# The projection onto random features: three half-precision products in place of one in single precision

## The chip, the cores and the metric

The kernel runs on one core of a Trainium2 chip. The metric is the device time of one execution in microseconds (us). The kernel before was timed in three runs; the median is 825.49 us, the lowest 822.68, the highest 827.31.

## What is computed

One decoder layer over x of shape (4, 512, 512): attention with random features, then a gated layer with dynamic integer quantization, then a gated feed-forward whose weights are looked up in a table of 16 values. The change touches the first part alone:

```python
q = (h @ Wq.T + bq)          # 16 heads of 32
k = (h @ Wk.T + bk)          # 8 heads of 32
q = q * cos + rotate_half(q) * sin        # the same for k
x = x / max(norm(x), 1e-6)                # per head
p = einsum('...d,ed->...e', x, R)         # R: 16 x 32, random
feats = concat([sin(p), cos(p)]) / sqrt(32)
kv  = einsum('bhsf,bhsd->bsfd', feats_k, v)     # summed over the heads
out = einsum('bhsf,bsfd->bhsd', feats_q, kv) @ Wo.T + bo
x = x + out
```

The rest of the layer is `x + quantized_gated(layernorm(x), side, ctx)` and `x + ffn(layernorm(x))` with `ffn(u) = (silu(u @ G.T) * (u @ U.T)) @ D.T`, where G, U (1376 x 512) and D (512 x 1376) are `lut[index]`.

## The kernel before, in words

The four batches go one after the other through four kinds of streams of steps. Streams A, B, C, D prepare a batch (layer norm, transposition, projection to q, k, v, rotation, normalization); m, n, o, p attend (random features, scores, mixing, output projection); w, x, y, z are the quantized layer; f, g, h, i the feed-forward. Stream e decodes the lookup-table weights in 33 chunks. A chunk is nine letters: one compaction of indices (ScalarE, from a loaded buffer), four groups of comparisons (`onehot`, VectorE, and TensorE's matmuls on them), two evictions (`weight`, ScalarE) and two further groups of matmuls (`second`). The feed-forward of a batch can't start before all chunks are decoded.

The order of the work is written out by hand in one string, `MERGE` (L51): each letter takes the next step of its stream. Every engine, and SyncE which issues the loads and stores, runs through the same string and does in order what the step asks of it; semaphores hold the engines together. So a step that has to wait holds up all that is behind it on its engine.

A tile is 128 tokens of a batch (four tiles). The steps of a tile around the change: `qkv` (TensorE, L943 to L948) multiplies by high and low half-precision parts, three products for each; `product` (L884) writes such a triple. `evict` (ScalarE, L603) squares and copies the result to `sq` (the same memory as `qT`), `q` and `vtok`, after the projection of the tile before it (`turn_ready`). `length` (VectorE L753, L755, then GpSimd L512) forms the inverse norms. `turned` multiplies by cosine (VectorE L758) and by sine (GpSimd L520). `rot` (VectorE, L760 to L769) adds, multiplies by the norm and transposes in blocks into `qT`. `proj` (TensorE, L949 to L956) adds a quarter turn for the cosine half by a half-precision matmul (L954) and multiplies `qT` by `rc_sb`, the matrix R over 2 pi, in single precision (L955), in two column pieces of 512 and 256. `whole` (ScalarE L614), `part` (VectorE L772) and `sine` (ScalarE L617) make the features; `score`, `masked`, `mix`, `o_high`, `o_low` follow, and after four tiles `wo` and `x1`.

Two loads of the quantized layer are named in the prediction: `ctxT`, issued behind the last `w_copy` of the first round (L455) and read by `peak_w` (L795), and x1, issued behind the last `x_copy` (L458) and read by `x2` (L853).

Of the kernel before, what the change touches and what calls it, by code (L numbers as in the profile page):

```python
# [8 lines left out]
F16 = mybir.dt.float16  # L9
# [42 lines left out]
    "AAweeAeeeeAeAAAAAAAeeeAAeAeeewAeeeeAAeeeAAmmAeeeeeeemmAmAmmmmwAAmeemeeAeemAmAeememmeemmAAmmeAeeeemeeeeeeeeeemm"  # L52
    "eeeAmmeeeemeAmeeeeeeeeeeeemeAeeeememmeeeeemeeeeeemeemeemememeeemememmmemmeeeemweeeeeeeweweeeweeeeeeeeeeBwwwwBB"
    "eewweeBewwBBBBBeBeeweeweeeeBeeeeBeeBeweeeweeBBwBewwBeneeBwwneeeeeeewwwwneeeeeewweeeeeeeeeweewneeeeeeeewwwwenee"
    "eeeeeeBBnwwwwwwwenwwnwwBnBneeeewneweBeeeeeeeeeeBewBennnwwnwwwwnBeBneeeeewneewweeeeeeeeeweneeeeneeeeweeBweeeeee"
    "wweeeeeewewBwnwwewwnBewewwnnewneeeeennweexeBneeeeeneneeeneeewneeeeneenwweeeeneenewwwenewwwwwnnnxnwwwwnnnwwwxwf"
    "xxxfffxfxfxxffxCCxfxfCfffCfCCCCCCfCxxCxfffCCffxCfxxfCCofffxooCxfoCxxfxxxxfoxofxxxoxfxxfxCxxxoCffxxxxfxxCffxxox"
    "xxxoxxoooCxxxxxfCxfofoxoffoxfoCxCxfCfoCoxCfoxfoCxffffooxfxfxxxxoxyCfffofxxoxfxfxffxxxofoooxxxofooxoxoxfoxxfoxf"
    "fxxoxfoxxofooyoyyfyfxyffyDyfyffyyyfyDfDyyDyDDyDDDDDyffDfDyyDDfffDyDggggygypgypyyypgypyypgyDDgpyypyyggpyygpDgyD"
    "gDgppgygDDyypypgyyggggpgypyyDgyygyypDpDypyyyyyygpDgpDggyggypggpgyyggggppygggygygyypggyggDyypygggpygpDpgypgyygp"  # L60
    "gpgggggpyyyyyygpgppgggggpypyyyzpygpypgygpyygpgygypyygggggzggyzzggzgzzzzhhhzzzzzzhzhhhhhzhhzhhhzhhhhhhzhzhzhhzh"
    "zhzhhhzzhzzhzzhzhzzzhhzhzhhhzzzhzzzhhhhzzzzzhzzhhzhzhhzzzzzhhhhhzzhhzhhhzzhhzhzzzhzzhhzzhzzhhzzzzzzhzzhzhzzzzh"
    "hhhzhhhzzzzzhzzzhzhhiiiiiiiiiiiiiiiiiiiiiiiiiiiiiiiiiiiiiiiiiiiiiiiiiiiiiiiiiiiiiiiiiiiiiiiiiiiiiiiiiii")


def prepare_steps(b):
    for kind in ("stats", "shift", "norm"):
        yield kind, b, 0
    if b == 0:
        yield "weights", 0, 0  # L70
        yield "weights", 0, 1
    for k in range(KD):
        yield "xT", b, k
        yield "xsplit", b, k
    for m in range(TILES):
        for kind in ("qkv", "evict", "length", "turned", "rot"):
            yield kind, b, m
# [89 lines left out]
def decoder_kernel(nc, xperm, xnat, side, sideT, ctx_w, ctxT, wqkv, bqkv, wo, bo, rmat, lut, gidx, uidx, didx,  # L167
                   cosN, sinN, mask, ident, rowsel, quarter, out):
    with ExitStack() as ctx:
        def sb(name, shape, dt):  # L170
            return ctx.enter_context(nc.sbuf_tensor(name, shape, dt))
# [20 lines left out]
        rc_sb = sb("rc_sb", [P, P], F32)  # L192
        quarter_h = sb("quarter_h", [P, P], F16)
# [46 lines left out]
        sq = qT  # L240

# [9 lines left out]
        def quant_buffers(home):  # L251
# [62 lines left out]
            sem("qn_ready"), sem("qT_ready"), sem("qcos_ready"), sem("qsin_ready"), sem("rot_ready"))  # L314
        turn_ready, whole_ready, part_ready, feat_ready = (
# [219 lines left out]
        def _(act):  # L535
# [31 lines left out]
            def step(kind, b, m):  # L567
# [35 lines left out]
                elif kind == "evict":  # L603
# [7 lines left out]
                    nc.scalar.activation(vtok, v_psum, ACT.Copy, scale=1.0 / WSCALE).then_inc(v_ready, 1)  # L611
                elif kind == "whole":
# [52 lines left out]
        def _(dve):  # L665
# [3 lines left out]
            def constants():  # L669
# [5 lines left out]
                V.tensor_copy(quarter_h[0:1, :], quarter_sb).then_inc(setup_v, 1)  # L675

# [33 lines left out]
            def step(kind, b, m):  # L710
# [45 lines left out]
                elif kind == "turned":  # L756
                    dve.wait_ge(q_ready, n)
                    V.tensor_tensor(heads(qcos), heads(q), cos_sb[:, m, :].unsqueeze(1).broadcast_to([P, HQK, DH]),  # L758
                                    ALU.mult).then_inc(qcos_ready, 1)
                elif kind == "rot":  # L760
# [8 lines left out]
                    V.transpose(qT, qcos).then_inc(qT_ready, 1)  # L769
                elif kind == "part":  # L770
# [110 lines left out]
        def _(pe):  # L881
# [15 lines left out]
            def step(kind, b, m):  # L897
# [235 lines left out]
```

## Time and profile before

| | us |
|---|---|
| median of three runs | 825.49 |
| the profiled execution | 821.43 |
| its span on the core | 819.6 |
| TensorE busy | 751.3 |
| VectorE busy | 491.7 |
| ScalarE busy | 328.1 |
| GpSimd busy | 179.2 |

The profile is one execution of the program. Its span runs from the first to the last instruction; 1.8 us of the execution's time lie around it. Busy is the time in which an engine ran an instruction. Matmuls overlap in a pipeline, so the duration of one (0.38 us for 512 half-precision columns) is longer than the distance at which they follow each other.

### The profile page before, as it was taken

Reading aid. Unit: us, or ns where it says so; the run is one execution under the profiler, and the core shown is the slowest. Engines: PE = TensorE matmul, PEld = TensorE weight load, DVE = VectorE, ACT = ScalarE, POOL = GpSimd, SP = SyncE. Lnnn points to the kernel's source line nnn. Section 1 sums busy time; section 2 is a strip of 40 time slices with the busy share of each in tenths; the row PEclk is TensorE's granted clock in tenths of the full one; section 3 lists DMA queues with packets and bytes.
Section 4 is the critical chain, followed back from the end, with each engine's and each line's share of the span. In section 5 each row is a group of like instructions: output and inputs, shape, how many; then the busy total and the mean of one; then the engine's idle time right before and its main releaser. Section 6 shows DMA issues by size and latency. Waiting matters only on the chain.

```text
span 819.6 us, 13208 instructions
## 1 busy us (share of the span) xinstructions
PE 751.3 (92%) x5472; PEld 376.9 (46%) x5472; DVE 491.7 (60%) x915; ACT 328.1 (40%) x514; POOL 179.2 (22%) x123
## 2 busy tenths in 40 slices
PE   1879889889898799999999999999999999999988
PEld 0434343435344355455554545455544555444443
DVE  4747866897688785786775754765633746421111
ACT  3544774858459445243441233343212333112200
POOL 1063300031132002434320033441101212002210
PEclk9899999999999899999999999999999999999999
DMA  9533243523225143111108311101234010400011
GB/s 284 165 83 86 68 102 111 172 63 104 80 63 145 43 142 124 58 43 36 58 10 282 111 31 40 40 14 53 90 90 128 1 52 31 150 26 1 1 45 59
DMA packets 71067, 67.34 MB, mean 82 GB/s; under 512 B 22682, under 2 KB 47771, under 8 KB 71007
## 3 DMA queue, kind: packets, MB, share of 16 engines
q1 hardware_dynamic: 71006, 66.49, 26.7%
q8 instruction: 43, 0.70, 0.3%
q14 instruction: 18, 0.14, 0.1%
HBM read 51.80 MB, written 14.68 MB: 81 GB/s over the span
## 4 chain that ended last, share of the span: by engine, by line
PE 64%; DVE 10%; issue 9%; ACT 6%; DMA 6%; POOL 4%; SPq 1%; POOLq 0%; DVEq 0%; ACTq 0%
PE cb L889 32%; PE fb L889 14%; DVE dec L736 3%; POOL rn L512 2%; PE qb L1009 2%; PE qb L1027 2%; PE cb L922 2%; PE cb L910 2%; PE fb L955 2%; DMA xa<-xperm 2%; PE fb L962 1%; PE fb L971 1%; ACT onehot_src L581 1%; PE qb L994 1%; DMA hT<-x_dram 1%
## 5 line engine op out<-in xcount | busy, mean ns | idle before, releaser
L512 POOL TENSOR_TENSOR rn<-rn,mhalf 128x24 f32<-128x24 f32 x16 | 72.0, 4502 | 187.0 <-DVE rn L755 187.0
L889 PE MATMUL cb<-down,hT 128*128 128x512 f16 (+1 forms) x462 | 103.0, 379 | 2.7 <-POOL hT L528 2.7
L910 PE MATMUL cb<-dec 128*128 128x512 f16 x264 | 71.2, 396 | 30.3 <-DVE dec L736 28.4
L736 DVE TENSOR_SCALAR dec<-onehot_src 128x1024 f16<-128x1024 f16 x264 | 93.6, 426 | 8.1 <-PE cb L922 5.1
L889 PE MATMUL cb<-x3T,gate_h 128*128 128x512 f16 (+1 forms) x312 | 92.8, 379 | 2.8 <-DVE x3T L864 1.9
L889 PE MATMUL cb<-x3T,up_h 128*128 128x512 f16 (+1 forms) x312 | 92.9, 379 | 0.0
L528 POOL TENSOR_TENSOR hT<-sil,hT 128x512 f16<-128x512 f32 (+1 forms) x44 | 52.1, 1184 | 180.6 <-ACT hT L565 180.6
L889 PE MATMUL fb<-wqkv_h,xnT 128*128 128x512 f16 x256 | 83.9, 390 | 0.0
L889 PEld LDWEIGHTS cb<-down,hT 128*128 128x128 f16 (+1 forms) x462 | 45.0, 98 | 55.3 <-POOL hT L528 3.2
L922 PE MATMUL cb<-dec 128*128 128x512 f16 x264 | 66.8, 394 | 0.5 <-ACT down L593 0.5
L869 DVE TENSOR_TENSOR sil<-sil,cb 128x512 f32<-128x512 f32 (+1 forms) x39 | 26.7, 685 | 60.6 <-PE cb L889 60.5
L565 ACT ACTIVATE hT<-sil 128x512 f16<-128x512 f32 (+1 forms) x44 | 27.6, 627 | 86.1 <-DVE sil L869 86.1
L889 PE MATMUL cb<-x3T,up_l 128*128 128x512 f16 (+1 forms) x156 | 59.1, 379 | 0.0
L889 PE MATMUL cb<-x3T,gate_l 128*128 128x512 f16 (+1 forms) x156 | 59.1, 379 | 0.0
L910 PEld LDWEIGHTS cb<-dec 128*128 128x128 f16 x264 | 22.4, 99 | 68.4 <-DVE dec L736 35.8
L889 PE MATMUL fb<-wqkv_l,xnT 128*128 128x512 f16 x128 | 49.8, 389 | 0.0
L889 PEld LDWEIGHTS cb<-x3T,gate_h 128*128 128x128 f16 (+1 forms) x312 | 31.1, 100 | 35.0 <-DVE x3T L864 2.1
L889 PEld LDWEIGHTS cb<-x3T,up_h 128*128 128x128 f16 (+1 forms) x312 | 30.8, 100 | 32.4 <-DVE sil L869 0.2
L490 POOL TENSOR_TENSOR rstdq<-rstdq,mhalf 128x4 f32<-128x4 f32 x8 | 8.4, 1045 | 154.3 <-DVE rstdq L703 154.3
L656 ACT ACTIVATE sil<-cb 128x512 f32<-128x512 f32 (+1 forms) x39 | 23.1, 592 | 47.4 <-PE cb L889 42.6
L922 PEld LDWEIGHTS cb<-dec 128*128 128x128 f16 x264 | 26.6, 102 | 33.1 <-issue 5.3
L889 PE MATMUL fb<-wo_h,region 128*128 128x512 f16 x128 | 40.7, 379 | 0.0
(161 smaller groups left out, 1214.2 us busy)
## 6 DMA issues: line engine op xcount, KB each, us to landing
sil<-gidx SPq DMA_DIRECT2D x20, 256.0 KB, 3.9
dec<-uidx SPq DMA_DIRECT2D x20, 256.0 KB, 3.9
xa<-xperm SPq DMA_DIRECT2D x16, 256.0 KB, 4.5
xa<-xnat SPq DMA_DIRECT2D x4, 1024.0 KB, 5.0
x_dram<-xa SPq DMA_DIRECT2D x16, 256.0 KB, 3.6
sil<-x_dram SPq DMA_DIRECT2D x16, 256.0 KB, 2.8
out<-sil SPq DMA_DIRECT2D x16, 256.0 KB, 2.0
dec<-sideT SPq DMA_DIRECT2D x3, 1024.0 KB, 6.8
```

What stands on the lines that cost most here:

```text
L512: nc.gpsimd.tensor_tensor(rn[:], rn[:], mhalf[:], ALU.pow).then_inc(rn_ready, 1)
L528: nc.gpsimd.tensor_tensor(hT[0:M, 1, m, :], sil[0:M, m % 2, :], hT[0:M, 0, m, :], ALU.subtract).then_inc(h_lo, 1)
L565: nc.scalar.activation(hT[0:M, 0, u, :], sil[0:M, u % 2, :], ACT.Copy).then_inc(h_hi, 1)
L656: nc.scalar.activation(sil[0:M, m % 2, :], ffn_bank(b, 2 * m)[0:M], ACT.Silu, scale=1.0 / WSCALE).then_inc(silu_ready, 1)
L736: last = V.tensor_scalar(onehots[:, g % RING, v, :], onehot_src[:, b % 2, :], float(2 * (2 * m + v)), None, ALU.is_equal)
L869: V.tensor_tensor(sil[0:M, m % 2, :], sil[0:M, m % 2, :], ffn_bank(b, 2 * m + 1)[0:M], ALU.mult).then_inc(h_ready, 1)
L889: last = T.matmul(dst, a, b, start=start and n == 1, stop=stop and n == total)
L910: last = T.matmul(cb[:, 0, :], table[:, 2 * m + v, :], onehots[:, g % RING, v, 0:DEC], start=m + v == 0, stop=2 * m + v == PAIRS - 1)
L922: last = T.matmul(cb[:, 1, :], table[:, n, :], onehots[:, g % RING, v, DEC:2 * DEC], start=n == 0, stop=n == PAIRS - 1)
L955: last = T.matmul(turn_psum[:, lo:hi], rc_sb[:], qT[:, lo:hi], start=False, stop=True)
L1009: last = T.transpose(qb[:, i, P * t:P * t + P], quant[b].operands[r][i][:, t, P * k:P * k + P], id32[:])
L1027: last = T.matmul(qb[:, (t + 1) % 2, :], x_cols, quant[b].intsT[r][1][k], start=(k == 0), stop=(k == kd - 1))
```

## The change

The projection takes high and low half-precision parts of `qT` and of the matrix, and three products (high by high, high by low, low by high) where one single-precision product stood. Two steps are added to each tile's preparation: `q_high`, a copy to half precision on ScalarE, and `q_low`, a subtraction on VectorE. Their results lie in the memory of `qcos`, so `turned` waits for the previous projection. The matrix is split once, at the start. The string `MERGE` has 32 letters more and is another order throughout. In it `q_high` and `q_low` follow `rot` directly in all 16 tiles.

```diff
 MERGE = (
-    "AAweeAeeeeAeAAAAAAAeeeAAeAeeewAeeeeAAeeeAAmmAeeeeeeemmAmAmmmmwAAmeemeeAeemAmAeememmeemmAAmmeAeeeemeeeeeeeeeemm"
-    "eeeAmmeeeemeAmeeeeeeeeeeeemeAeeeememmeeeeemeeeeeemeemeemememeeemememmmemmeeeemweeeeeeeweweeeweeeeeeeeeeBwwwwBB"
...
+    "AAAeAAeAAAAAAwAAAeeAeeeeeAeAAAAeeAAmeemeeAeemememmemmAmAAAAmAemeeeeAeemmmemmAmemAAAAmeeemeememeAeeeeeeAememeee"
+    "memmeeeeeeeeAeeeeeAAAeemeeeeeemmmeeeememmemeeemmeeeeemeeeeeeeeemmeeeemwmweeemmeeeeeeemeeweeeweeweeeeweeeeeeBwe"
...
-        for kind in ("qkv", "evict", "length", "turned", "rot"):
+        for kind in ("qkv", "evict", "length", "turned", "rot", "q_high", "q_low"):
...
+        rc_h = sb("rc_h", [P, P], F16)
+        rc_l = sb("rc_l", [P, P], F16)
...
+        qT_h, qT_l = (qcos.bitcast(F16)[:, NQK * a:NQK * a + NQK] for a in range(2))
...
+                elif kind == "q_high":
+                    act.wait_ge(qT_ready, n)
+                    nc.scalar.activation(qT_h, qT, ACT.Copy).then_inc(qT_hi, 1)
...
+                dve.wait_ge(setup_v, 2)
+                V.tensor_copy(rc_h[:], rc_sb[:]).then_inc(rc_ready, 1)
+                dve.wait_ge(rc_ready, 1)
+                V.tensor_tensor(rc_l[:], rc_sb[:], rc_h[:], ALU.subtract).then_inc(rc_ready, 1)
...
                 elif kind == "turned":
                     dve.wait_ge(q_ready, n)
+                    if n > 1:
+                        dve.wait_ge(turn_ready, n - 1)
...
+                elif kind == "q_low":
+                    dve.wait_ge(qT_hi, n)
+                    V.tensor_tensor(qT_l, qT, qT_h, ALU.subtract).then_inc(qT_lo, 1)
...
                 elif kind == "proj":
-                    pe.wait_ge(qT_ready, n)
+                    pe.wait_ge(qT_lo, n)
+                    if n == 1:
+                        pe.wait_ge(rc_ready, 2)
                     if m:
                         pe.wait_ge(o_lo, n - 1)
                     for lo, hi in ((0, 512), (512, NQK)):
                         T.matmul(turn_psum[:, lo:hi], quarter_h[:], ones2[:, 0:1].broadcast_to([P, hi - lo]), start=True, stop=False)
-                        last = T.matmul(turn_psum[:, lo:hi], rc_sb[:], qT[:, lo:hi], start=False, stop=True)
+                        last = product(turn_psum[:, lo:hi], [(rc_h[:], rc_l[:], qT_h[:, lo:hi], qT_l[:, lo:hi])], start=False)
```

## Rows read from the trace of the kernel before

**Rows 1.** The page, busy time, share of the span and instructions of each engine
```profile
PE 751.3 (92%) x5472; PEld 376.9 (46%) x5472; DVE 491.7 (60%) x915; ACT 328.1 (40%) x514; POOL 179.2 (22%) x123
```
**Rows 2.** Stages: length; busy us of PE, PEld, DVE, ACT, POOL; PEclk, DMA share, GB/s
```profile
52.00:82.00 30.00, 26.72 (x356) 13.65 (x355) 20.12 (x37) 14.80 (x23) 13.47 (x6) 1.00 0.32 89
82.00:134.00 52.00, 46.03 (x432) 20.38 (x431) 37.47 (x79) 31.85 (x45) 6.36 (x3) 0.97 0.36 92
134.00:202.00 68.00, 59.94 (x357) 29.48 (x356) 57.30 (x136) 52.32 (x79) 10.29 (x7) 1.00 0.40 109
202.00:210.00 8.00, 5.42 (x85) 2.80 (x84) 3.78 (x6) 1.92 (x5) 6.50 (x3) 0.97 0.43 134
210.00:218.00 8.00, 8.00 (x31) 3.49 (x30) 7.00 (x14) 2.75 (x5) 0.00 (x0) 0.81 0.46 131
...
266.00:274.00 8.00, 3.13 (x69) 1.60 (x70) 4.43 (x12) 1.56 (x2) 0.00 (x0) 0.81 0.36 125
274.00:282.00 8.00, 8.00 (x28) 3.37 (x27) 6.06 (x12) 4.16 (x6) 0.00 (x0) 0.76 0.00 0
...
309.00:727.00 418.00, 411.39 (x3000) 216.32 (x3000) 251.28 (x419) 133.55 (x226) 105.04 (x71) 1.00 0.22 71
```
**Rows 3.** Waits of TensorE to 310 us: total us, times, longest
```profile
PE cb L910 <- DVE dec L736: 28.4, 11, 14.8
```
**Rows 4.** TensorE's timeline at a projection: start, us, line, tiles, shape, idle before
```profile
50.31 0.39 PE L954 MATMUL fb<-ones,quarter_h 128*128 128x512 f16 x1 [2.93 <-DVE region L769]
50.53 1.02 PE L955 MATMUL fb<-region,rc_sb 128*128 128x512 f32 x2
51.39 0.27 PE L954 MATMUL fb<-ones,quarter_h 128*128 128x256 f16 x1
51.50 0.60 PE L955 MATMUL fb<-region,rc_sb 128*128 128x256 f32 x2
51.94 0.38 PE L910 MATMUL cb<-dec 128*128 128x512 f16 x1
```
**Rows 5.** Groups by line and shape: count, busy us, mean ns, idle before
```profile
L565 ACT ACTIVATE hT<-sil 128x512 f16<-128x512 f32 x40 | 25.1, 628 | 80.4 <-DVE sil L869 80.4
L593 ACT ACTIVATE down<-cb 64x512 f16<-64x512 f32 x42 | 24.8, 592 | 21.4 <-PE cb L910 16.9 <-PE cb L922 3.5
L763 DVE TENSOR_TENSOR region<-region 128x768 f32<-128x768 f32 x16 | 15.2, 953 | 14.8 <-POOL region L520 14.7
L617 ACT ACTIVATE region<-region 128x768 f32<-128x768 f32 x16 | 13.5, 841 | 6.1 <-DVE region L772 6.1
```
**Rows 6.** Line L758: durations in ns, least, median, most
```profile
L758 DVE TENSOR_TENSOR region<-region,cos_sb x16: 945/952/1797, 40.3 to 558.3; 128x768 f32<-128x768 f32 x16
```
**Rows 7.** Timeline from 45 to 100 us: one tile's chain
```profile
52.14 0.81 ACT L614 ACTIVATE region<-fb 128x768 f32<-128x768 f32 x1 [7.95 <-PE fb L955]
52.84 0.81 ACT L607 ACTIVATE region<-fb 128x768 f32<-128x768 f32 x1
...
55.09 4.81 POOL L512 TENSOR_TENSOR rn<-rn,mhalf 128x24 f32<-128x24 f32 x1 [7.91 <-DVE rn L755]
...
59.86 1.97 POOL L520 TENSOR_TENSOR region<-region,sin_sb 128x384 f32<-128x384 f32 x2
...
61.86 0.96 DVE L763 TENSOR_TENSOR region<-region 128x768 f32<-128x768 f32 x1 [0.90 <-POOL region L520]
...
63.92 0.98 DVE L769 STREAM_TRANSPOSE region<-region 128x768 f32<-128x768 f32 x1
...
67.67 0.80 ACT L607 ACTIVATE region<-fb 128x768 f32<-128x768 f32 x1
```
**Rows 8.** Timeline from 0 to 45 us: the second compaction
```profile
18.31 1.15 ACT L581 ACTIVATE onehot_src<-dec,parity 128x1024 f16<-128x1024 uint16 x1 [3.50 <-DMA dec<-uidx]
```
**Rows 9.** VectorE's timeline from 80 to 310 us: two waits for loads
```profile
207.49 1.22 DVE L795 TENSOR_REDUCE small<-hT 128x2 f32<-128x1024 f32 x1 [3.74 <-DMA hT<-ctxT]
...
269.83 0.69 DVE L853 TENSOR_TENSOR hT<-hT 128x512 f32<-128x512 f32 x1 [3.54 <-DMA hT<-x_dram]
```

More of the change, by code:

```diff
@@ L51 @@
 MERGE = (
-    "AAweeAeeeeAeAAAAAAAeeeAAeAeeewAeeeeAAeeeAAmmAeeeeeeemmAmAmmmmwAAmeemeeAeemAmAeememmeemmAAmmeAeeeemeeeeeeeeeemm"
-    "eeeAmmeeeemeAmeeeeeeeeeeeemeAeeeememmeeeeemeeeeeemeemeemememeeemememmmemmeeeemweeeeeeeweweeeweeeeeeeeeeBwwwwBB"
-    "eewweeBewwBBBBBeBeeweeweeeeBeeeeBeeBeweeeweeBBwBewwBeneeBwwneeeeeeewwwwneeeeeewweeeeeeeeeweewneeeeeeeewwwwenee"
-    "eeeeeeBBnwwwwwwwenwwnwwBnBneeeewneweBeeeeeeeeeeBewBennnwwnwwwwnBeBneeeeewneewweeeeeeeeeweneeeeneeeeweeBweeeeee"
-    "wweeeeeewewBwnwwewwnBewewwnnewneeeeennweexeBneeeeeneneeeneeewneeeeneenwweeeeneenewwwenewwwwwnnnxnwwwwnnnwwwxwf"
@@ L57 @@
[L57 to L61, printed above, removed]
@@ L62 @@
-    "zhzhhhzzhzzhzzhzhzzzhhzhzhhhzzzhzzzhhhhzzzzzhzzhhzhzhhzzzzzhhhhhzzhhzhhhzzhhzhzzzhzzhhzzhzzhhzzzzzzhzzhzhzzzzh"
-    "hhhzhhhzzzzzhzzzhzhhiiiiiiiiiiiiiiiiiiiiiiiiiiiiiiiiiiiiiiiiiiiiiiiiiiiiiiiiiiiiiiiiiiiiiiiiiiiiiiiiiii")
+    "AAAeAAeAAAAAAwAAAeeAeeeeeAeAAAAeeAAmeemeeAeemememmemmAmAAAAmAemeeeeAeemmmemmAmemAAAAmeeemeememeAeeeeeeAememeee"
+    "memmeeeeeeeeAeeeeeAAAeemeeeeeemmmeeeememmemeeemmeeeeemeeeeeeeeemmeeeemwmweeemmeeeeeeemeeweeeweeweeeeweeeeeeBwe"
+    "wweeeeBeBweeeeeeweweeeeeeeeeweeBeeewBBBBBwBBeeeweeBBeeeeewBwewBeBBBBeewwnewenwBeeneeweenweweweeeBneenwewwwwnwB"
@@ new lines @@
+    "nwenwwBBBBneeeeBeBnwBenewwnwwewwnewwwnwBBBBewnweennwnewweweeeeeewneeeeeeeweeeeeweeeBneeeeneeBeewwnwnwwneneneee"
+    "eeeeeeewewwweeeeewwweewBeeeeeewBBBewweeeneeewewneeeeeweeeennweeeeneeeeeeeeexnwewneeweenwweeeenneeeweewewwnewnw"
+    "enwwnwwxxnwwwnnxfffxxffffCxfxCCxfxffffxxxxCCxCfCCCxCfCxffxCfCxCfCfxffxCCCCfxxffffffxfxxxoxxooxCxfCxxxoxoxofxxf"
+    "CxxxxxxxfxooCCCoxCxxxoffxxxxxoffxxoxfxfxffffCfxxfxoCfffxCfoxxxxxfoxxxoxfoxxxoCCCCxxxoxoxxxfxffxCfoCfoxfffffffx"
+    "fofofxxxooCfxxCCCffooyooffxxoofxoofoooyyooooofofoyfyyfffDyyDyyDfffyDDDyyyDgyDDDDggyggyggyyyyDgggDggDygDyygyggy"
@@ new lines @@
+    "DDDygyDgggggggDypyygyDgyygygyggpyDyygypygyyygygDDDyyypgggygyyppgyggppyggyypypgpyygypgpygyygDyDypgDgyyypDgggDDD"
+    "pggygggpggyggypyypyypyyyygppyDggyygygyygyppgyDyDDggpgpypgDDDggyypyyppgyyppzpgpgppgzppppyppppgzzzgzggzzzhzhzzzh"
+    "hhzhhhzzhhhhzhhhzhhhhhzzhhhhhhzzzhzzhzzhhhhzzzzhhhhzzzzhhzzzhhzhhzzzhzzzzhzzhhzhhzhzzzzzzhzhhhhzhzzhhhhzzhhhhz"
+    "zzzhzzhzzzhzhhzzzzhhhhzzzhzzzzzzzzhhhhhhzzhzzzzhzzhhiiiiiiiiiiiiiiiiiiiiiiiiiiiiiiiiiiiiiiiiiiiiiiiiiiiiiiiiii"
+    "iiiiiiiiiiiiiiiiiiiiiiiii")
@@ L314, in decoder_kernel @@
             sem("qn_ready"), sem("qT_ready"), sem("qcos_ready"), sem("qsin_ready"), sem("rot_ready"))
+        qT_hi, qT_lo, rc_ready = sem("qT_hi"), sem("qT_lo"), sem("rc_ready")
         turn_ready, whole_ready, part_ready, feat_ready = (
```

## The prediction

> **What bounds the kernel now.** I read the page's busy shares first [rows 1], then a table of the span cut into stages [rows 2], then what TensorE waited for, and last the timelines of single stages. TensorE is busy 751 of 819.6 us, but that is an average over two different halves. From 309 us on, where the feed-forward matmuls fill every gap, it is busy 411 of 418 us at a granted clock of 1.00: there the time is TensorE's work and nothing else. Before 309 us the lookup-table weights are decoded (33 chunks, each 8 VectorE comparisons, 16 matmuls, 5 ScalarE instructions) while batches 0 and 1 go through attention, and nothing is saturated for long: between 134 and 202 us VectorE is busy 57.3 of 68 us and TensorE 59.9 [rows 2]; TensorE's largest wait of that half is for VectorE's comparisons [rows 3]. So the change has to be priced twice: by TensorE's work after 309 us, and by latency and VectorE's time before.
>
> **What it removes.** The projection of a tile is a broadcast matmul and a single-precision one, for 512 and for 256 columns. In the timeline the first single-precision pair starts at 50.53 and the next instruction at 51.39, the second pair at 51.50 and the next at 51.94 [rows 4]: 0.86 + 0.44 = 1.30 us. A half-precision matmul of 512 columns holds the array 0.22 us (50.31 to 50.53), one of 256 columns 0.11 us (51.39 to 51.50). Three of each are 0.98 us. That is 0.32 us less a tile, 5.1 us over 16 tiles. The eight tiles of batches 2 and 3 lie after 309 us, so 2.6 us come off in full there; the added steps of these tiles have VectorE at 251 of 418 us and ScalarE at 134 to lie beside [rows 2], and the feed-forward covers their latency. If that cover fails for a tile, it costs the 1.7 us worked out below. I take -2.6, bounds -4 and +2.
>
> **What it adds to each tile.** q_high is a ScalarE copy of 128x768 from SBUF to half precision. The nearest rows are the sine, 128x768 in SBUF, 0.84 us, and the high half of h, 128x512 from single to half precision, 0.63 us [rows 5]: 0.85. q_low is a VectorE subtraction over 128x768; the sum L763 of that size took 0.95 [rows 5]. Bound above: L758, the same size, ran from 0.945 to 1.797 us [rows 6], and its long ones lie beside GpSimd's products. The Trainium skill, GPSIMD Engine Reference, "1. Specifications", says that GpSimd's SBUF interfaces are shared with VectorE and contended by instructions with two SBUF inputs; q_low is one, and by that rule the eight tiles before 309 us would pay 0.85 us more each, 6.8 us, and the sum below would be +4.2 in place of -2.6. The trace bears the rule out for L758 alone. GpSimd's work on this tile is over when q_low starts, so I keep 0.95 and use 1.8 for the upper bound. Two hand-offs cost about 0.1 us each. Between transposition and projection the tile gains 0.85 + 0.95 + 0.2 - 0.32 = 1.7 us (bounds 1.4 and 2.5). The two low parts of the matrix are two VectorE instructions on 128x128, once, under half a microsecond beside the weight loads. The new wait of "turned" on the previous projection costs nothing: q itself is written by ScalarE only after that projection.
>
> **The order is new too.** The string of steps was written afresh, so moved work counts more than the edit. I walked both strings by counting decode letters (9 to a chunk) ahead of marked steps.
>
> *Batch 0, to 134 us.* The first tiles form a chain: eviction at 52.84, sum of squares, GpSimd's power of 4.81 us, its two products, three VectorE steps, projection, next eviction at 67.67 [rows 7], 14.8 us a tile. The change adds 1.7, but in the new string the next eviction stands ahead of the rounding copy L614, not behind it (52.14 to 52.84): -0.7. So +1.0 a tile, +3.0 for three. At the start ScalarE no longer has the second compaction, which waited 3.50 us for its load [rows 8], ahead of the weight copies: -1.3. But at the third projection only 30 decode letters are done, where 39 were before: one chunk of 16 x 0.22 = 3.5 us is still owed, and both strings have done 107 letters at the last x1 of the batch. The fourth tile adds 1. Against that stands the stage from 82 to 134 us, where TensorE idles 6 of 52 us [rows 2], and where the new string puts a chunk between the output products; I give back 2. Sum: 3.0 - 1.3 + 3.5 + 1 - 2 = +4.2, bounds 0 and +8.
>
> *Batch 1, 134 to 309 us.* In the new string q_low follows the transposition directly on VectorE with q_high between them on ScalarE, so VectorE stands still for q_high and then works: 1.9 us a tile, and what is queued behind it are the comparisons on which TensorE waits most. Four tiles are 7.6 us; VectorE is busy some 84% here, and I count half: +3.8, bounds 0 and +9.
>
> *Two stalls that the new string opens.* VectorE waited 3.74 us for ctxT and 3.54 us for the returning x1 [rows 9], since the reader stands right behind the step that lets the load start. TensorE idled 2.6 and 4.9 us in these stretches, and its clock showed 0.81 and 0.76 in the next ones [rows 2], worth 0.19 x 8 + 0.24 x 8 = 3.4 us: 10.9 together. In the new string there are three rotation steps, a q_low, four comparison groups, and the first steps of the next tile (some 9 us of VectorE) between the last w_copy and peak_w, and two whole chunks between x_copy 5 and x2. Both loads are then in time. Of 10.9 I take 8, bounds 0 and 10.9, since other work waits in their place.
>
> **Sum.** +4.2 + 3.8 - 8 - 2.6 = -2.6 us. The profiled execution took 821.43 us, of which 819.6 is span and 1.8 lies around it; it is 4.1 us below the median of the runs shown, 825.49. Since the result is compared as a median, I put the difference on that: 822.9 us. A kernel of this spread can't be told from no change within about 0.5%, 4.1 us, so this forecast is "no change that can be measured", with 821.5 to 829.5 as its own range.
>
> **Rivals.** *Faster.* Both stalls go and nothing waits in their place (-10.9), VectorE's pauses are filled because the comparisons run far enough ahead (+1 in place of +3.8), and batch 0 pays only its chain (+2). With -2.6 that is -10.5: 815. For it: both stalls stand plainly in the trace, and the decoded one-hots have a ring of four groups. Against it: that ring is one chunk deep, and TensorE already waits 28 us for the comparisons [rows 3].
>
> *Slower.* ScalarE runs its queue in order, and q_high stands behind whatever evictions were put ahead of it. Two pairs of weight copies of 0.59 us [rows 5] are 2.4 us; if q_high starts that late in batches 0 and 1, VectorE stands 2.4 us more in each of five tiles (the first three of batch 0 have slack on VectorE, 20.1 of 30 us busy [rows 2]), and the comparisons behind it come late by 12 us, of which half reaches TensorE: +6. With only half of the stalls recovered (-4 in place of -8) the sum is -2.6 + 6 + 4 = +7.4: 833. It decides from about 1 us between the end of the transposition and the start of q_high. TensorE's clock would make it worse: after the idle of 4.9 us the granted clock was 0.81 and 0.76 where it is 1.00 else [rows 2], the mark of a drop from 2.4 to 1.2 GHz for part of the stretch. The Trainium skill, TensorE: Matmul & The Clock Gate, "Why this matters for your kernels", asks that no idle gaps be left between bursts of matmuls; a longer wait ahead of each projection of batch 0 opens such gaps, and by that rule batch 0 would pay up to another 3.4 us, the price of the two drops seen.
>
> *It does nothing for TensorE.* If each of six shorter matmuls paid for its weight load, the 0.32 us would be gone: 825.5, still inside "no change". The half-precision matmuls in [rows 4] stand at 0.22 us with their loads hidden, which speaks against it.
>
> **How the numbers follow.** No measurable change 0.38, faster 0.36, slower 0.26. A q_low of 1.8 us beside GpSimd in all tiles has 0.05 of the slower chance: at its full price it ends at 825.5 + 4.2 = 829.7, the edge of it. The faster case is close behind because two of its terms, the stalls and TensorE's work after 309 us, are read from rows, while the costs are estimates from order. The range takes both rivals nearly whole: 813 to 832.
>
> **What would show it.** The projection's six half-precision matmuls should take 0.98 us where 1.30 stood. From the start of the feed-forward to the end the kernel should need 2.6 us less. The start of the feed-forward, 309 us now, should lie between 304 and 313. VectorE's waits for ctxT and for x1 should be gone, and its wait for q_high should appear, about 1 us a tile; 2 us or more would be the slower rival. Third projection of batch 0 near 82 to 84 us. The prediction is wrong if the new order moves the start of the feed-forward by more than 6 us either way, for instance by a load that I haven't seen.

## The result and the profile after

The changed kernel took 832.57 us in the median of four runs (830.75 to 835.41), the kernel before on the same chip 824.09 (821.57 to 827.31). The ratio is 1.0107 with a 95% interval from 1.0065 to 1.0150: slower by 8.8 us, where 2.6 us less were forecast, and half a microsecond above the upper end of the range. The profiled execution of the changed kernel took 835.41 us, 2.8 above its median; that of before lay 4.1 below the median of the runs shown with it. Trace against trace the change therefore looks larger (14.0 us) than it is.

The busy time of the engines, after (share of the span, instructions):

```profile
PE 753.3 (90%) x5504; PEld 379.9 (46%) x5504; DVE 508.5 (61%) x933; ACT 341.6 (41%) x530; POOL 180.0 (22%) x123
```

Against [rows 1] VectorE has 16.8 us more and ScalarE 13.5, nearly all of it what was added: 16 subtractions of 0.96 us and 16 copies of 0.84. TensorE should have 5.1 us less and has 2.0 more.

The projection itself is what was forecast. TensorE's timeline at the third tile, after, which answers to [rows 4]:

```profile
83.39 0.39 PE L973 MATMUL fb<-ones,quarter_h 128*128 128x512 f16 x1 [0.72 <-DVE region L786]
83.62 0.59 PE L906 MATMUL fb<-region,rc_h 128*128 128x512 f16 x2
84.05 0.38 PE L906 MATMUL fb<-region,rc_l 128*128 128x512 f16 x1
84.27 0.27 PE L973 MATMUL fb<-ones,quarter_h 128*128 128x256 f16 x1
84.38 0.38 PE L906 MATMUL fb<-region,rc_h 128*128 128x256 f16 x2
84.59 0.27 PE L906 MATMUL fb<-region,rc_l 128*128 128x256 f16 x1
84.70 0.81 PE L927 MATMUL cb<-dec 128*128 128x512 f16 x3
```

From 83.62 to 84.27 and from 84.38 to 84.70 are 0.97 us for what took 1.30 before. So the saving is real, and the loss is elsewhere.

The stages show where. The cuts are the last x1 of batch 0, the last x1 of batch 1 (a little ahead of the feed-forward) and the end of the span; columns as in [rows 2]. Before:

```profile
0.00:133.80 133.80, 101.50 (x892) 47.20 (x892) 87.16 (x169) 68.81 (x94) 29.68 (x24) 0.96 0.46 131
133.80:307.30 173.50, 152.60 (x1186) 74.20 (x1184) 140.65 (x311) 111.53 (x171) 31.82 (x17) 0.97 0.35 102
307.30:819.60 512.30, 497.21 (x3397) 255.51 (x3396) 263.93 (x436) 147.75 (x250) 117.74 (x82) 1.00 0.19 63
```

After:

```profile
0.00:143.90 143.90, 101.70 (x897) 48.29 (x898) 90.18 (x175) 72.29 (x98) 29.64 (x24) 0.91 0.43 118
143.90:316.20 172.30, 151.80 (x1200) 74.93 (x1199) 146.69 (x317) 115.53 (x176) 31.81 (x17) 0.96 0.38 105
316.20:833.60 517.40, 499.76 (x3411) 256.69 (x3409) 271.59 (x443) 153.73 (x256) 118.52 (x82) 0.99 0.19 62
```

Batch 0 is 10.1 us longer, batch 1 1.2 shorter, and the long stage in which TensorE is nearly always busy is 5.1 longer. TensorE's idle time there (length less busy) grew from 15.1 to 17.6 us, and its busy time grew by 2.5 although it has 2.6 us less to do; its granted clock is 0.99 where it was 1.00, and 0.91 in place of 0.96 in batch 0. A mean below 1.00 means that part of the stage ran at the lower of the two levels, 1.2 in place of 2.4 GHz.

What TensorE waited for up to 316 us, after (total us, times, longest), the two largest that concern the change:

```profile
PE fb L973 <- DVE region L786: 14.8, 6, 4.8
PE cb L927 <- DVE dec L748: 10.1, 7, 3.3
```

The first row is the projection (L973) that stands for the low part (L786). Before, up to 310 us, it stood less, for the transposition:

```profile
PE fb L954 <- DVE region L769: 4.5, 4, 2.9
```

The second row after answers to [rows 3]; of the 28.4 us there, 14.8 were one wait, so there is less waiting for comparisons than before (10.1 against 13.6).

VectorE's waits of batch 1 (140 to 316 us), after: all rows on loads, and the row on the high part.

```profile
DVE region L786 <- ACT region L619: 3.6, 4, 0.9
DVE statsa L753 <- DMA xa<-xperm: 2.7, 1, 2.7
DVE small L812 <- DMA dec<-sideT: 1.5, 1, 1.5
```

Both stalls of [rows 9] are gone, as forecast. The subtraction waits 0.9 us for the copy in each tile, and in all 16 it is the same 0.9. The rival that gave 833 us wanted 2 us or more, a copy that starts late. It starts at once. One row of ScalarE's groups shows what comes with that (L619 is the copy to the high part; busy us, mean ns, then ScalarE's idle time just ahead of it):

```profile
L619 ACT ACTIVATE region<-region 128x768 f16<-128x768 f32 x16 | 13.5, 843 | 77.6 <-DVE region L783 77.5
```

ScalarE works 13.5 us on the 16 copies, but ahead of them it stands 77.5 us at the wait for the transposition (L783). What that does was the question for the experiments.

### The profile page after: what moved, and what is told of

It is laid out like the page before. It is cut to its first block, busy times and chain, and to the rows that moved or that the text cites. A ratio compares the mean times of both kernels' runs of the same rounds, so it can differ in the third digit from the quotient of the medians.

```text
span 833.6 us, 13323 instructions
## 1 busy us (share of the span) xinstructions
PE 753.3 (90%) x5504; PEld 379.9 (46%) x5504; DVE 508.5 (61%) x933; ACT 341.6 (41%) x530; POOL 180.0 (22%) x123
## 4 chain that ended last, share of the span: by engine, by line
PE 57%; DVE 14%; issue 11%; ACT 6%; POOL 6%; DMA 4%; SPq 1%; POOLq 0%; DVEq 0%; ACTq 0%
PE cb L906 28%; PE fb L906 13%; PE cb L927 4%; PE cb L939 3%; POOL rn L517 3%; DVE dec L748 3%; POOL region L525 2%; PE qb L1028 2%; DMA xa<-xperm 2%; DVE region L777 1%; DVE region L783 1%; DVE region L780 1%; PE qb L1046 1%; PE fb L981 1%; ACT onehot_src L586 1%
## 5 line engine op out<-in xcount | busy, mean ns | idle before, releaser
L533 POOL TENSOR_TENSOR hT<-sil,hT 128x512 f16<-128x512 f32 (+1 forms) x44 | 52.4, 1192 | 221.7 <-ACT hT L570 221.7
L906 PE MATMUL cb<-x3T,up_h 128*128 128x512 f16 (+1 forms) x312 | 94.7, 386 | 0.0
L927 PE MATMUL cb<-dec 128*128 128x512 f16 x264 | 72.0, 404 | 11.4 <-DVE dec L748 10.1
L619 ACT ACTIVATE region<-region 128x768 f16<-128x768 f32 x16 | 13.5, 843 | 77.6 <-DVE region L783 77.5
```

The lines of the kernel that those rows point to most:

```text
L533: nc.gpsimd.tensor_tensor(hT[0:M, 1, m, :], sil[0:M, m % 2, :], hT[0:M, 0, m, :], ALU.subtract).then_inc(h_lo, 1)
L619: nc.scalar.activation(qT_h, qT, ACT.Copy).then_inc(qT_hi, 1)
L906: last = T.matmul(dst, a, b, start=start and n == 1, stop=stop and n == total)
L927: last = T.matmul(cb[:, 0, :], table[:, 2 * m + v, :], onehots[:, g % RING, v, 0:DEC], start=m + v == 0, stop=2 * m + v == PAIRS - 1)
```

## The experiments

Medians in us, and ratios to the kernel before on the same chip, with 95% intervals. The last column is the difference of the ratio to that of the first run, times 824 us; it carries the uncertainty of both, 3 to 6 us.

| kernel | median | ratio | against the new order alone |
|---|---|---|---|
| new order alone | 814.28 | 0.9868 (0.9837 to 0.9898) | |
| split alone, old order | 843.75 | 1.0208 (1.0165 to 1.0252) | |
| split in batches 2 and 3 alone, old order | 832.26 | 1.0080 (1.0052 to 1.0107) | |
| products only (constant operands) | 813.32 | 0.9859 (0.9797 to 0.9922) | -0.7 |
| ScalarE's copy, work without wait | 815.22 | 0.9910 (0.9895 to 0.9925) | +3.5 |
| ScalarE's copy, wait without work | 818.79 | 0.9964 (0.9943 to 0.9984) | +7.9 |
| ScalarE's copy beside | 823.38 | 0.9994 (0.9968 to 1.0021) | +10.4 |
| ScalarE's copy ahead of the projection | 825.18 | 0.9999 (0.9969 to 1.0028) | +10.8 |
| copy and subtraction beside, no hold of VectorE | 827.74 | 1.0025 (0.9988 to 1.0062) | +12.9 |
| copy beside and hold of VectorE | 826.23 | 1.0026 (0.9999 to 1.0053) | +13.0 |
| both steps, nothing waits for them | 833.41 | 1.0103 (1.0068 to 1.0138) | +19.4 |
| both steps beside the projection | 836.58 | 1.0131 (1.0078 to 1.0185) | +21.7 |
| both steps ahead, old product | 838.45 | 1.0178 (1.0129 to 1.0226) | +25.5 |
| the change | 832.57 | 1.0107 (1.0065 to 1.0150) | +19.7 |
| the change, copy on VectorE | 826.11 | 1.0021 (0.9998 to 1.0043) | +12.6 |

### Order and arithmetic apart

Unless said otherwise a diff is against the changed kernel. The first run keeps the new string and everything but the arithmetic (the two steps do nothing; the new wait of `turned` stays):

```diff
-                    pe.wait_ge(qT_lo, n)
+                    pe.wait_ge(qT_ready, n)
...
-                        last = product(turn_psum[:, lo:hi], [(rc_h[:], rc_l[:], qT_h[:, lo:hi], qT_l[:, lo:hi])], start=False)
+                        last = T.matmul(turn_psum[:, lo:hi], rc_sb[:], qT[:, lo:hi], start=False, stop=True)
```

> The new order of steps with the old arithmetic: one single-precision product, no q_high, no q_low, no new wait. Theory 1 (the order itself costs the time): about as slow as the changed kernel or slower, since the 0.32 us a tile of TensorE are not saved: ratio to before 1.010 to 1.016, the last x1 of batch 0 still some 6 to 10 us later than before (133 us), the feed-forward starting after 312 us. Theory 2 (the added steps on the tile's chain and on VectorE cost the time): near the kernel before, 0.995 to 1.002, batch 0 ending within 4 us of before.

The second keeps the old string and takes the arithmetic, with both steps behind each `rot` (lines against the kernel before):

```diff
     for name in MERGE:
-        yield next(named[name])
+        step = next(named[name])
+        yield step
+        if step[0] == "rot":
+            yield "q_high", step[1], step[2]
+            yield "q_low", step[1], step[2]
```

> The old order of steps with the new arithmetic, q_high and q_low put right behind the transposition in all 16 tiles. Theory 1 (the order costs): ratio 0.996 to 1.004, the first half 0 to 4 us longer, 2.6 us less behind it. Theory 2 (the added steps cost): 1.008 or more, with the first half 10 us or more longer.

The third is the second with the arithmetic in batches 2 and 3 only (`SPLIT_FROM` is 2), whose tiles lie after 309 us:

```diff
-        if step[0] == "rot":
+        if step[0] == "rot" and step[1] >= SPLIT_FROM:
```

> The old order, with the new arithmetic in batches 2 and 3 alone; batches 0 and 1 keep the single-precision product. If TensorE alone sets the time behind the start of the feed-forward and the added steps lie beside it: 2.6 us less than before, ratio 0.995 to 0.998. If the added latency is not covered there: 1.000 or more.

The order gains 10.8 us, more than either theory had expected, and the split costs 17 to 20, on the old order (+2.1%) as on the new (+2.4%). The two are about additive, so the written-out order is not what the split suffers from. With the split in the late batches alone, the feed-forward starts where it did (309.65 us against 309.20), and from there to the end 517.45 us pass where 510.40 did: the step of the forecast that reads -2.6 is +7. What TensorE waited for from 309 to 620 us, in that kernel, and then the row of before for the same wait:

```profile
PE fb L981 <- DVE region L791: 5.2, 3, 2.9
```

```profile
PE fb L954 <- DVE region L769: 1.0, 1, 1.0
```

The stages of the new order alone, to be set against the two fences of stages above:

```profile
0.00:136.10 136.10, 97.80 (x889) 46.98 (x890) 86.34 (x172) 68.80 (x94) 29.65 (x24) 0.99 0.45 124
136.10:302.10 166.00, 150.71 (x1188) 75.00 (x1190) 142.01 (x313) 112.30 (x172) 31.85 (x17) 0.98 0.40 110
302.10:812.10 510.00, 497.67 (x3391) 255.75 (x3392) 265.34 (x434) 147.97 (x248) 118.55 (x82) 1.00 0.20 63
```

The order costs 2.3 us in batch 0, and gains 7.5 in batch 1, where the two stalls are gone, and 2.3 later. On top of it the split costs 7.8, 6.3 and 7.4 us in the three stages.

### Which part of the split costs

Products without steps: the moving operands are constant tiles, and the projection waits for the transposition.

```diff
-                    pe.wait_ge(qT_lo, n)
+                    pe.wait_ge(qT_ready, n)
...
+                        last = product(turn_psum[:, lo:hi], [(rc_h[:], rc_l[:], wqkv_h[:, 0, lo:hi], wqkv_l[:, 0, lo:hi])], start=False)
```

> The new order with three half-precision products, but without the two added steps: the products read two constant half-precision tiles (slices of the projection weights) in place of the parts of q, and the projection waits for the transposition as before. The true random-feature arguments are left out of the computation; the instructions of the rest are the same. Theory 'steps on the chain': 809 to 814, equal to the new order alone or below it by up to 5 us. Rival 'products': 825 to 833.

Steps without products: the change with the single-precision product put back behind the wait for the low part.

```diff
                     pe.wait_ge(qT_lo, n)
...
+                        last = T.matmul(turn_psum[:, lo:hi], rc_sb[:], qT[:, lo:hi], start=False, stop=True)
```

> The changed kernel with both added steps (high copy on ScalarE, low subtraction on VectorE) still ahead of the projection, which waits for the low part, but with the old single-precision product. It answers to the new order alone (814.28) and to the whole change (832.57). Theory 'steps on the chain' (the 18 us are the added steps, because the projection stands at the end of a chain that decides the tile's cycle): 832 to 838, at or above the whole change, as the products' small saving (some 0.3 us a tile) is gone. Rival 'products' (three half-precision products cost more than the rows say): 814 to 820. Rival 'half and half': 822 to 827.

The products show no cost: 813.32 without the steps, and with the steps the change is 5.9 us below the kernel that makes the old product (forecast: 5.1). How much they save is 0.7 us by the one comparison and 5.9 by the other, and each carries over 5 us. The loss is in the two steps. I had put that down to the projection's delay, so the next run takes the delay away and leaves the steps, with the old product:

```diff
-                    pe.wait_ge(qT_lo, n)
+                    pe.wait_ge(qT_ready, n)
...
                     if n > 1:
                         act.wait_ge(turn_ready, n - 1)
+                        act.wait_ge(qT_lo, n - 1)
```

> The new order with both added steps run at their places, but read by nobody: the projection waits for the transposition alone and makes the old single-precision product, so that copy and subtraction run beside it (the next tile's squares, which overwrite the transposed q, also wait for the subtraction). It tells the engines' occupancy (0.84 us on ScalarE, 0.96 us plus a 0.91 us hold on VectorE per tile) from the delay of the projection. Theory 'delay on the chain': 814 to 819. Rival 'occupancy' (VectorE or ScalarE are what the tile's cycle waits for): 826 to 833.

And one has half of the delay, the copy alone (`pe.wait_ge(qT_hi, n)`, old product, no subtraction):

> The new order with the high copy on ScalarE alone ahead of the projection (0.84 us and its hand-off, some 0.95 us per tile), no subtraction, old single-precision product. Dose: half of the delay of both steps. Theory 'delay on the chain': 822 to 826, half of the way from 814.3 to the run with both steps and the old product. Rival 'the subtraction and the hold of VectorE cost it all': 814 to 817.

The first of these refutes the delay as the cause of the whole. With a projection that waits for neither step the kernel still takes 836.58 us, above both ranges that were expected; over the whole kernel the delay is worth only the 3.8 us between it and the run with both steps ahead, and that difference carries 6 us. The second gave the number that the delay asked for, 825, and would have confirmed a wrong cause had it stood alone.

The stages say where the delay counts. Batch 0 with both steps ahead and the old product, and then all three stages with both steps beside the projection:

```profile
0.00:146.20 146.20, 102.48 (x889) 48.99 (x890) 90.25 (x176) 72.22 (x98) 29.66 (x24) 0.95 0.43 116
```

```profile
0.00:139.70 139.70, 100.58 (x889) 46.04 (x890) 89.80 (x175) 72.27 (x98) 28.73 (x24) 0.98 0.45 121
139.70:316.30 176.60, 154.89 (x1189) 75.66 (x1191) 146.89 (x317) 115.65 (x176) 31.82 (x17) 0.96 0.38 103
316.30:834.40 518.10, 500.60 (x3391) 256.70 (x3393) 271.42 (x443) 153.91 (x256) 118.24 (x82) 0.99 0.19 62
```

The lengths of the same three stages in the traces of all kernels on the new order, in us. Each row is one execution, and a difference of 2 or 3 us in one stage can be chance: the copy that waits for nothing has 2.3 more in batch 0, at a granted clock of 0.93 where the new order alone has 0.99.

| kernel | batch 0 | batch 1 | from there to the end |
|---|---|---|---|
| new order alone | 136.1 | 166.0 | 510.0 |
| products only (this execution is 6.8 us under its median) | 133.7 | 165.5 | 505.6 |
| ScalarE's copy, work without wait | 138.4 | 166.5 | 509.1 |
| ScalarE's copy, wait without work | 135.4 | 170.2 | 510.5 |
| ScalarE's copy beside | 137.9 | 171.1 | 512.8 |
| ScalarE's copy ahead of the projection | 139.0 | 169.1 | 512.3 |
| copy and subtraction beside, no hold of VectorE | 141.4 | 172.1 | 515.6 |
| copy beside and hold of VectorE | 140.0 | 168.3 | 514.7 |
| both steps, nothing waits for them | 138.8 | 176.5 | 518.0 |
| both steps beside the projection | 139.7 | 176.6 | 518.1 |
| both steps ahead, old product | 146.2 | 172.1 | 517.0 |
| the change | 143.9 | 172.3 | 517.4 |
| the change, copy on VectorE | 141.7 | 170.8 | 512.2 |

Taking the delay away shortens batch 0 by 6.5 us. So there the delay counts; but batch 1 is 4.5 us longer without it, for a reason that was not followed, and the late stage is no shorter. There the steps are paid for whether the projection waits for them or not.

### ScalarE: its work, or its wait

Three kernels keep ScalarE's copy only, with the old product, no subtraction, and nobody who waits for the copy but the next squares on ScalarE itself (in the third not even those). The whole copy:

```diff
-                    pe.wait_ge(qT_lo, n)
+                    pe.wait_ge(qT_ready, n)
...
+                        act.wait_ge(qT_hi, n - 1)
```

> The new order with the high copy alone on ScalarE at its place, read by nobody, with the old single-precision product that waits for the transposition alone; no subtraction, no wait on VectorE. ScalarE works 0.84 us more per tile. Theory 'VectorE's time': 814 to 818, as the new order alone. Rival 'ScalarE': 826 or more. The same copy ahead of the projection gave 825.18; if this run gives that too, the delay of the projection is not what it cost.

The wait without the work, one column of 768:

```diff
-                    nc.scalar.activation(qT_h, qT, ACT.Copy).then_inc(qT_hi, 1)
+                    nc.scalar.activation(qT_h[:, 0:1], qT[:, 0:1], ACT.Copy).then_inc(qT_hi, 1)
```

> The new order, old single-precision product behind the transposition, no subtraction; ScalarE's copy at its place is cut to one column of 768 but still waits for the transposition. So ScalarE's queue is held as by the whole copy (77.5 us of idle time ahead of the 16 copies, with evictions and other work queued behind) but does next to no work. Theory 'the hold of ScalarE's queue': 821 to 825, as the whole copy beside (823.38). Rival 'ScalarE's work' (0.84 us per tile): 814 to 817.

The work without the wait:

```diff
-                    act.wait_ge(qT_ready, n)
-                    nc.scalar.activation(qT_h, qT, ACT.Copy).then_inc(qT_hi, 1)
+                    nc.scalar.activation(scrap[:], wqkv_h[:, 0, 0:NQK], ACT.Copy).then_inc(qT_hi, 1)
```

> The new order, old single-precision product behind the transposition, no subtraction; ScalarE's copy at its place has its size (128x768) but reads a constant tile and writes a tile of its own, so that it waits for nothing and nobody waits for it. ScalarE works some 0.8 us more per tile and is held at no point. Theory 'the hold of ScalarE's queue': 813 to 817, as the new order alone (814.28). Rival 'ScalarE's work': 821 to 825.

A copy that nobody waits for costs 10.4 us by the ratios: 7.9 for the wait and 3.5 for the work, which add up to it within the 3 us that each carries. By the medians alone the wait costs 4.5 us (818.79, between the two ranges that were expected) and the work 0.9; the kernel before was 2 us faster beside these two runs than beside the new order alone. So the wait costs some 4 to 8 us, more than the work.

Where it costs them is in the stages of the wait without work (batch 1 and the late stage), in its copies of the late stage alone, and in the late stage of the whole copy beside:

```profile
135.40:305.60 170.20, 153.42 (x1189) 76.00 (x1191) 142.98 (x313) 112.71 (x176) 31.81 (x17) 0.96 0.40 107
305.60:816.10 510.50, 497.53 (x3391) 255.88 (x3392) 264.58 (x434) 148.73 (x256) 118.00 (x82) 1.00 0.20 63
```

```profile
L620 ACT ACTIVATE region<-region 128x1 f16<-128x1 f32 x8 | 1.6, 206 | 46.3 <-DVE region L784 46.3
```

```profile
309.00:821.80 512.80, 498.18 (x3391) 255.75 (x3392) 264.54 (x434) 154.09 (x256) 117.97 (x82) 1.00 0.20 63
```

The wait alone adds 4.2 us to batch 1. To the late stage it adds half a microsecond, although ScalarE stands 46.3 us of its 78.4 there, and the whole copy adds 2.8. So it is not the length of the standing that is paid for.

How a wait costs time in batch 1 is to be seen in ScalarE's timeline. First the new order alone, one tile of batch 1 from its eviction (L612) to the next (columns: start, length, line, operands, and in brackets the idle time before it):

```profile
174.26 0.81 ACT L612 ACTIVATE region<-fb 128x768 f32<-128x768 f32 x1 [4.05 <-PE fb L900]
...
179.67 0.59 ACT L598 ACTIVATE up_h<-cb 64x512 f16<-64x512 f32 x1
180.29 0.59 ACT L598 ACTIVATE up_l<-cb 64x512 f16<-64x512 f32 x1
180.91 1.15 ACT L586 ACTIVATE onehot_src<-dec,parity 128x1024 f16<-128x1024 uint16 x1
183.76 0.60 ACT L640 ACTIVATE hT<-qb 128x512 bf16<-128x512 f32 x1 [1.71 <-PE qb L1020]
188.16 0.81 ACT L619 ACTIVATE region<-fb 128x768 f32<-128x768 f32 x1 [3.81 <-PE fb L966]
188.87 0.81 ACT L612 ACTIVATE region<-fb 128x768 f32<-128x768 f32 x1
```

Then the same tile with the copy beside (L620 is the copy, L623 the rounding, L613 the eviction):

```profile
178.06 0.81 ACT L613 ACTIVATE region<-fb 128x768 f32<-128x768 f32 x1 [4.04 <-PE fb L904]
...
190.10 0.85 ACT L620 ACTIVATE region<-region 128x768 f16<-128x768 f32 x1 [6.64 <-DVE region L784]
190.97 0.59 ACT L598 ACTIVATE up_h<-cb 64x512 f16<-64x512 f32 x1
191.58 0.59 ACT L598 ACTIVATE up_l<-cb 64x512 f16<-64x512 f32 x1
192.20 1.15 ACT L586 ACTIVATE onehot_src<-dec,parity 128x1024 f16<-128x1024 uint16 x1
193.38 0.60 ACT L644 ACTIVATE hT<-qb 128x512 bf16<-128x512 f32 x1
193.87 0.81 ACT L623 ACTIVATE region<-fb 128x768 f32<-128x768 f32 x1
194.56 0.82 ACT L613 ACTIVATE region<-fb 128x768 f32<-128x768 f32 x1
```

In the first kernel two weight copies, an expansion of indices and a copy for the quantized layer, some 3 us together, run while the tile's norm and rotation are made elsewhere; ScalarE is free when the projection is done, and the next eviction comes 14.6 us after this one. In the second ScalarE reaches the copy early, stands 6.64 us at its wait, and these four stand behind it. They run beside and behind the projection (190.12 to 192.77 us on TensorE), and the rounding and the next eviction come behind them: 16.5 us from eviction to eviction, 1.9 more, of which the copy's own length is 0.85.

The same on VectorE's side, where the remaining 9 to 11 us of both steps beside are, first its work without the hold and then the hold without the work; both stand beside the old product as in the run that refuted the delay:

```diff
-                    dve.wait_ge(qT_hi, n)
+                    dve.wait_ge(qT_ready, n)
-                    V.tensor_tensor(qT_l, qT, qT_h, ALU.subtract).then_inc(qT_lo, 1)
+                    V.tensor_tensor(qT_l, qT, wqkv_h[:, 0, 0:NQK], ALU.subtract).then_inc(qT_lo, 1)
```

> The steps beside the projection again (nobody's operands, old single-precision product, projection waits for the transposition alone), but the subtraction doesn't wait for ScalarE's copy: it subtracts a constant half-precision tile (a slice of the projection weights), so that VectorE works 0.96 us more per tile without first standing still for 0.91 us. The low part that it writes is not the true one, and nobody reads it. It answers to the new order alone (814.28) and to the steps beside with the hold (836.58). Theory 'VectorE's time' (the 22 us of the steps beside are the 1.87 us per tile for which VectorE's queue is taken): 822 to 828, about half. Rival 'the wait itself' (the hold does it all): 814 to 818. Rival 'ScalarE' (its 0.84 us copy does it): 833 to 838.

```diff
-                    V.tensor_tensor(qT_l, qT, qT_h, ALU.subtract).then_inc(qT_lo, 1)
+                    V.tensor_tensor(qT_l[:, 0:1], qT[:, 0:1], qT_h[:, 0:1], ALU.subtract).then_inc(qT_lo, 1)
```

> The steps beside the projection, with the subtraction cut to one column of 768: VectorE still waits for ScalarE's copy (0.91 us per tile) but then works only some 0.06 us. Nobody reads the parts; old single-precision product behind the transposition. Theory 'VectorE's time' (standing still counts as work does): 822 to 828. Rival 'work alone counts' (a hold is absorbed, since VectorE has idle time anyway): 814 to 818.

827.74 and 826.23 both lie in the range written for VectorE's time, but the copy beside, expected at 814 to 818 or at 826 and more, is at 823.38 itself. Work alone and hold alone therefore add 2.6 us each to the copy, and both together 11.3. (The one column takes 0.16 us, not the 0.06 that was expected.) To see whether the surplus comes from the next squares' wait for the subtraction, the last run has a subtraction of constants into a tile of its own, behind the same hold:

```diff
                     dve.wait_ge(qT_hi, n)
-                    V.tensor_tensor(qT_l, qT, qT_h, ALU.subtract).then_inc(qT_lo, 1)
+                    V.tensor_tensor(heads(scrap[:]), cos_sb[:, m, :].unsqueeze(1).broadcast_to([P, HQK, DH]), heads(wqkv_h[:, 0, 0:NQK]),
+                                    ALU.subtract).then_inc(qT_lo, 1)
```

> The steps beside the projection with copy, hold and subtraction at full size, but the subtraction reads constant tiles and writes a tile of its own, so that the next tile's squares need not wait for it; nothing at all waits for it but what stands behind it on VectorE. Old single-precision product behind the transposition. Against the kernel before, the steps beside stood at a ratio of 1.0131 and the copy beside at 0.9994. Theory 'VectorE's queue' (hold and work add up where neither alone is felt): 1.010 to 1.015, 832 to 838. Rival 'the wait of the next squares': 1.002 to 1.006, 826 to 830, the sum of the copy and the two halves.

1.0103, 9.0 us above the copy: of the surplus of 6 us over the two halves, 4 are there with nothing waiting for the subtraction. Each of these differences carries 3 to 5 us, so by the times alone neither the surplus nor its share is clear of chance. The stages place it: in the late stage the halves add up (1.9 for the hold, 2.8 for the work, 5.2 and 5.3 for both, on top of the copy), and in batch 1 both together make 5.4 and 5.5 in two traces where neither half stands out. What TensorE waited for VectorE's comparisons in batch 1 (window of the stage, total, times, longest) fits that, for the new order alone, the copy beside, the hold, the work, both beside, and both free, in this order:

```profile
PE cb L921 <- DVE dec L745: 5.9, 6, 3.2
```

```profile
PE cb L925 <- DVE dec L749: 7.8, 6, 4.6
```

```profile
PE cb L928 <- DVE dec L749: 6.5, 7, 3.5
```

```profile
PE cb L929 <- DVE dec L750: 7.8, 7, 3.2
```

```profile
PE cb L928 <- DVE dec L749: 12.0, 8, 4.3
```

```profile
PE cb L930 <- DVE dec L750: 11.9, 8, 4.2
```

In these traces up to about one microsecond a tile on VectorE leaves TensorE's wait where it was with the copy beside; 1.87 us (0.91 of hold, 0.96 of work) add 4 to 5 us to it in one batch.

### The copy on VectorE

```diff
-                    act.wait_ge(qT_ready, n)
-                    nc.scalar.activation(qT_h, qT, ACT.Copy).then_inc(qT_hi, 1)
+                    dve.wait_ge(qT_ready, n)
+                    V.tensor_copy(qT_h, qT).then_inc(qT_hi, 1)
```

> The changed kernel with q_high as a VectorE copy in place of the ScalarE copy. VectorE's single-source instruction on 512 columns took 0.48 us before, so 768 columns are estimated at 0.65 us, against 0.84 us and two hand-offs on ScalarE. If VectorE standing still for q_high is what costs, some 0.3 us a tile come back, 1.5 to 4 us in all: ratio to before 1.006 to 1.009. If the order costs, no change against the changed kernel: 1.010 to 1.012.

The whole change with the high part made by VectorE took 826.11 us, about 7 less, where 1.5 to 4 were expected. Its row, and then its late stage:

```profile
L783 DVE CAST region<-region 128x768 f16<-128x768 f32 x16 | 8.9, 559 | 0.6
```

```profile
312.50:824.70 512.20, 496.21 (x3407) 254.71 (x3408) 277.34 (x450) 147.64 (x248) 118.75 (x82) 1.00 0.19 63
```

The copy takes VectorE 0.56 us there in place of a hold of 0.91, and ScalarE has no copy and no new wait. The stage after the feed-forward's start is 512.2 us against 517.4 for the change and 510.0 for the new order alone: most of what the late tiles paid comes back in this trace; 1.6 us of the 5.2 are idle time of TensorE, the rest is busy time at the higher granted clock (1.00 against 0.99). It is still 12 us above the new order with the old product, which at 814.28 us is faster than both kernels and the fastest that was run of those that compute the whole layer.

## Why the prediction was wrong, and where it was right

*The order: right in its sum, in part by luck.* Taken out of the sum, its parts were -1.9 in batch 0 (-0.7 three times, -1.3, +3.5, -2) and -8 for the two stalls: -9.9. Alone it measured -10.8 by the medians and -7.5 in the traces. In batch 0 the sign was wrong (+2.3): the -1.3 and the -2 rest on no row, and the -0.7 holds for two tiles only, since in the new string the fourth tile's eviction stands behind the rounding of the third. Batch 1 gained 7.5 with the stalls gone, and 2.3 came after 302 us that I hadn't looked for.

*What was removed: right in size.* 0.97 us in place of 1.30.

*The added steps: wrong, by 12 us.* Their parts in the sum were +6.1 in batch 0, +3.8 in batch 1 and -2.6 afterwards, +7.3. Against the new order alone they measured +7.8, +6.3 and +7.4 in the traces, and +19.7 by the ratios. The first two lie near what was forecast. The step that failed is the sentence that the late tiles "have VectorE at 251 of 418 us and ScalarE at 134 to lie beside", "and the feed-forward covers their latency": -2.6 with bounds -4 and +2, where +7.4 came (and +7 on the old order). That is an average over in-order queues, and it does not say what stands behind the added step. Beside a projection that waits for neither step the late stage is still 8.1 us longer: ScalarE's copy makes 2.8 of it (its wait 0.5), VectorE's hold and subtraction the other 5.3. Of the 8.1 us, 5.2 are idle time of TensorE, and 2.9 are more busy time for the same instructions, at a granted clock of 0.99. I priced the hold on VectorE, in batch 1 alone, and named what is queued behind it there; for the late tiles I named nothing, and nothing for the wait that the change puts on ScalarE (`qT_ready`), which makes some 4 us of batch 1. The bound of +2 allowed the cover to fail in fewer than three of the eight late tiles, at 1.7 us each.

The sign of being wrong that I had set myself came true: the feed-forward starts at 315.68 us in place of 309.20, 6.5 later. It was no unseen load: the new order alone starts it at 301.50, and the added steps put it back by 14.2.

*The chain of 1.7 us a tile: a good number, felt in batch 0.* Copy 0.84, subtraction 0.96, hold 0.91 and the projection's place (83.39 us, forecast 82 to 84) are as worked out. Without the delay batch 0 is 6.5 us shorter in the traces, but over the whole kernel only 3.8 of 25.5 us went away.

*The rival "slower": the right time by a wrong road.* 833 against 832.57 is luck: its copy was to come late behind ScalarE's evictions, and it decided from 1 us between transposition and copy. There is none: the evictions come late behind the copy. The profile sign that I had written for it (VectorE waiting 2 us or more) is absent. The half of its price that had the stalls only half recovered did not happen either.

*VectorE beside GpSimd.* The Trainium skill's rule that I weighed (GPSIMD Engine Reference, "1. Specifications") would have stretched the subtraction. In the changed kernel it was not stretched:

```profile
L786 DVE TENSOR_TENSOR region<-region x16: 957/959/959, 49.4 to 606.2; 128x768 f16<-128x768 f32 x16
```

Least, median and longest are within 2 ns. In 15 of the 16 tiles GpSimd runs nothing beside it. In the one at 362.59 us GpSimd starts a product with two inputs (L533) beside it; the subtraction keeps its 0.96 us, and the product takes 1.41 us where its median is 1.16. Of the five L758 before that lay beside GpSimd's products, three took 1.74 to 1.80 us and two 0.95, so the price of 0.85 us was the worst case even there.

*The clock.* In batch 0 the changed kernel has a granted clock of 0.91, where the new order alone has 0.99, and TensorE is busy 3.9 us longer there for less work. The Trainium skill (TensorE: Matmul & The Clock Gate, "Why this matters for your kernels") asks for no idle gaps. These traces do not show that the projection's new waits are the cause: with the same waits and the old product the clock there is 0.95, and with ScalarE's copy that waits for nothing it is 0.93. No run changed the clock by itself, so what part of the 7.8 us in batch 0 is its effect was not shown.

*Still open.* By which waits the hold and the subtraction reach TensorE in the late stage was not followed step by step: its idle time there is spread over many waits of a microsecond or two. In batch 1 the surplus of both together is shown as far as TensorE's waits for comparisons, in single traces. Why batch 1 is shorter when the projection waits is not known. The 3.8 us of the delay and the saving of the products are within what the ratios leave open.

## What to carry to other kernels

A step added to an in-order queue costs neither what it lasts nor what its engine stands still, but what the steps behind it make the busiest engine wait for. Ask how early the engine will reach the step, how long it will wait there, and which instructions behind it used to run in that time. Here ScalarE's standing cost some 4 us in batch 1, where weight copies stood behind it, and half a microsecond in the late stage, where it stood three times as long; in the late stage it was VectorE's queue that cost most. An idle engine with an in-order queue is no free cover for a step that waits for something late in a chain; here the step was cheaper on the engine that makes its input. And test a delay by taking it away, and look at the stages: the run that halved it gave just the number of the wrong theory.

## What was not expected of the hardware

ScalarE's copy of 128x768 took 0.84 us from a single-precision tile and 0.83 from a half-precision one, and one column still took 0.21 us:

```profile
L620 ACT ACTIVATE region<-region 128x1 f16<-128x1 f32 x16 | 3.3, 206 | 78.4 <-DVE region L784 78.4
```

VectorE made the same conversion to half precision in 0.56 us, where its subtractions of that size take 0.96; I had not thought of it as the faster engine for a plain copy.
